# Gathered attention of one token tile: scores as rows of (token, head), float32 keys turned with position at eviction, and VectorE norms of the probabilities

**Profile.** One profiled execution on the slowest core, in us unless ns is written; L12 is line 12 of the kernel. 1 busy time (PEld: TensorE's weight loads), 2 busy tenths in 40 slices (PEclk: granted clock), 3 DMA queues, 4 the chain that ended last, 5 costly groups with the idle time before them and its releaser, 6 DMA issues. The chain is left out here.

```text
span 1184.1 us, 23070 instructions
## 1 busy us (share of the span) xinstructions
PE 965.1 (81%) x8624; PEld 563.3 (48%) x8624; DVE 802.6 (68%) x1627; ACT 657.0 (55%) x1676; POOL 269.7 (23%) x198
## 2 busy tenths in 40 slices
PE   3788979688688987878769897978976889796895
PEld 2253452467335344356633534436762353534673
DVE  3645879498453697859827289786973539885985
ACT  1365557466436565747544656565663654674674
POOL 0322640000042372000103247000102307500000
PEclk9999989899689999889979998898978999987997
DMA  8010000774001010167301001037620100016650
GB/s 295 1 32 9 19 21 33 126 125 72 9 9 25 9 24 20 53 131 124 47 8 28 6 10 24 20 93 126 110 26 7 32 1 19 16 32 141 116 82 8
DMA packets 236477, 61.91 MB, mean 52 GB/s; under 512 B 221152, under 2 KB 231904, under 8 KB 236000
## 3 DMA queue, kind: packets, MB, share of 16 engines
q1 hardware_dynamic: 236352, 60.28, 25.2%
HBM read 45.45 MB, written 7.47 MB: 45 GB/s over the span
## 5 line engine op out<-in xcount | busy, mean ns | idle before, releaser
L2037 DVE TENSOR_REDUCE xnT<-PS 32x64 f32<-32x192 f32 x256 | 90.8, 355 | 35.8 <-ACT V L1914 32.6
L1663 PE MATMUL PS<-onehot,CX 128*96 128x512 bf16 x320 | 87.5, 407 | 32.4 <-DVE onehot L2012 28.5
L1898 ACT ACTIVATE KC<-PS 96x1024 bf16<-96x1024 f32 x64 | 65.0, 1016 | 59.0 <-PE PS L1663 58.9
L800 ACT ACTIVATE S<-PS,nmax 128x128 f32<-128x128 f32 x256 | 89.9, 396 | 13.1 <-DVE nmax L1036 13.1
L1883 POOL TENSOR_TENSOR SC<-SC,jrec 128x1280 f32<-128x1280 f32 x12 | 28.9, 2409 | 289.9 <-DVE jrec L2069 289.9
L1673 PE MATMUL PS<-onehot,XR 128*96 128x128 bf16 x1280 | 86.9, 225 | 1.1 <-DVE KR L2020 1.0
L1673 PEld LDWEIGHTS PS<-onehot,XR 128*96 128x96 bf16 x1280 | 80.6, 128 | 10.6 <-DVE KR L2020 7.4
L788 ACT ACTIVATE sq<-PS 128x512 f32<-128x512 f32 x64 | 38.1, 595 | 81.1 <-PE PS L448 60.5
L715 POOL TENSOR_TENSOR S<-S,rrec 128x1024 f32<-128x1024 f32 x32 | 60.7, 1896 | 78.3 <-DVE rrec L1041 78.2
L1701 PE MATMUL PS<-q3c,KC 96*128 96x128 bf16 x512 | 62.8, 227 | 14.7 <-DVE xnT L2037 11.7
L447 PE MATMUL PS<-hT,wts 128*128 128x512 f32 x128 | 70.3, 632 | 5.1 <-ACT hT L778 4.0
(11 more groups left out here) (246 smaller groups left out, 2278.2 us busy)
## 6 DMA issues: line engine op xcount, KB each, us to landing
q3c<-q_scratch SPq DMA_DIRECT2D x96, 96.0 KB, 3.3
q3r<-q_scratch SPq DMA_DIRECT2D x96, 96.0 KB, 3.7
idxb<-idx_scratch SPq DMA_DIRECT2D x32, 256.0 KB, 3.7
xn<-idx_scratch SPq DMA_DIRECT2D x32, 256.0 KB, 4.5
v<-v SPq DMA_DIRECT2D x56, 128.0 KB, 2.3
q_scratch<-q3s SPq DMA_DIRECT2D x16, 384.0 KB, 2.8
consts<-consts_dram SPq DMA_DIRECT2D x1, 2691.5 KB, 9.0
wts<-weights_dram SPq DMA_DIRECT2D x1, 2560.0 KB, 20.0
```

What stands on the lines that cost most here:

```text
L800: last = op(S[:, i, h, :], reg[:, h // 4, (h % 4) * P:(h % 4 + 1) * P], ACT.Exp, bias=nmax[:, i, h:h + 1], accum_out=rsum[:, i, h:h + 1])
L1663: last = mm(k.Z[0:96, e, :], k.CX[:, j, :], onehot[:, n % 2, j, e * 512:(e + 1) * 512], start=(j == 0), stop=(j == i))
L1898: op(KC[:, i % 2, :, :].rearrange("p t (g r) -> p t g r", g=GR)[:, :, :, q * RB:(q + 1) * RB], k.Z[0:96, :, :].rearrange("p a (r g t) -> p ...
L2037: last = ve.tensor_reduce(SN[32 * g:32 * g + 32, :, 8 * o:8 * o + 8].rearrange("p h t -> p t h"), part, AX.X, ALU.add)
```

**Starting point.**

| | us |
|---|---|
| launch, median of 3 (lowest, highest) | 1182.34 (1177.84, 1189.58) |
| span of the profiled execution | 1184.1 |
| PE busy / DVE busy / ACT busy / POOL busy | 965.1 / 802.6 / 657.0 / 269.7 |
| chain of work that ended last | L1830, L2012, L2037 and L1933 at 1% each |

**Computes.**

```python
c_kv = x @ W_dkv                                   # 32 wide
_, idx = jax.lax.top_k(I, kk)                      # kk = 96: a local window of 64, and 32 far tokens
key_c = (c_kv @ W_uk)[bi, idx]...                  # value likewise from W_uv
kr_sel = (x @ W_kr)[bi, idx]                       # 32 wide
query_r = _pope(c_q @ W_qr, angles_q)              # softplus, then turned by position
key_r = _pope(kr_sel, angles_k)                    # angle by the key's RANK 0..95 in the list
scores = (q_c . k_c + q_r . key_r) * scale         # 8 heads
attn = softmax(scores); out = (attn . v) @ W_out
```

**Patch.**

1. `attend`: one gather makes content latent and rope magnitude (both latent and softplus are now split in three parts in `CX`, once per pass, in `project`) in 24 matmuls of 32 output columns per source tile, spread over four quarters of the array; ScalarE evicts the content, and VectorE multiplies the magnitudes by the cosine and the sine of the rank while evicting (`KA`, `KS`, float32). `XR` and its work in `bridge` are gone.
2. Scores have a row for every (token, head) of 16 tokens. `local_scores`, a mask matmul and `far_scores` add into one PSUM region of four banks, so `take_scores`, `mask_local` and the join by transposes are gone; the softmax reads PSUM. Far scores are 96 small matmuls per tile; a row has 128 local and 128 far columns (four tokens' keys, three of them masked).
3. `turn_values` transposes gathered content for the values, and `spread_blocks` is gone. VectorE norms the probabilities of all four tiles (`join_norm`); GpSimd did three of them.
4. `bridge`: queries stay float32 in SBUF in the quarter layout (no split, no trip through DRAM; one swap of halves by DMA).
5. The pass loop is unrolled in Python, the semaphores count on, and the explicit barriers and semaphore clears are gone.

```diff
 # attend, tensor engine
-                for e in range(2):
-                    for j in range(i + 1):
-                        last = mm(k.Z[0:96, e, :], k.CX[:, j, :], onehot[:, n % 2, j, e * 512:(e + 1) * 512],
-                                  start=(j == 0), stop=(j == i))
...
-                for r in range(RB):
-                    for j in range(i + 1):
-                        last = mm(k.Y[0:96, r // 4, (r % 4) * P:(r % 4 + 1) * P], k.XR[:, j, q * RB + r, :],
-                                  onehot[:, n % 2, j, r * P:(r + 1) * P], start=(j == 0), stop=(j == i))
+            def gather(n):
...
+                for j in range(i + 1):
+                    hot = onehot[:, n % 2, j, :].rearrange("p (n q t) -> p q n t", q=4, t=16)
+                    for part in range(3):
+                        for kind in range(2):
+                            for q in range(4):
+                                last = mm(bank[quarter(q), kind * 256:(kind + 1) * 256].rearrange("p (n t) -> p n t", t=16),
+                                          k.CX[:, j, part, kind * 32:(kind + 1) * 32], hot[:, q, :, :],
+                                          start=(j + part + kind == 0), stop=(j == i and part == 2), skip_group_check=True)
...
+                for q in range(4):
+                    mm(k.PS[:, q, :], C("sel")[:, q * 64:(q + 1) * 64].bitcast(BF), mask, start=True, stop=False, skip_group_check=True)
+                for query, key in ((k.qc, k.kc4), (k.qb, k.kb4)):
                     for w in range(NW_T):
...
+                        for q in range(4):
+                            mm(S4[:, q, w, 0:SLOTS], query[quarter(q), 16 * n:16 * n + 16, :].rearrange("p t h -> p (t h)"),
+                               key[quarter(q), WIN * n:WIN * n + SLOTS], start=False, stop=False, skip_group_check=True)
...
+                for m, (query, key) in enumerate(((k.qc, KC), (k.qa, KA), (k.qs, KS))):
+                    for w in range(NW_T):
+                        for u in range(4):
+                            t0 = 16 * (NW_T * i + w) + 4 * u
+                            for q in range(4):
+                                last = mm(S4[quarter(u), q, w, SLOTS:],
+                                          query[quarter(q), t0:t0 + 4, :].rearrange("p t h -> p (t h)"),
+                                          key[quarter(q), i % 2, 4 * w + u, :, :].rearrange("p g r -> p (g r)"),
+                                          start=False, stop=(m == 2), skip_group_check=True)
...
+                for u in range(4):
+                    last = nc.tensor.transpose(bank[:, tile(u)], KC[:, i % 2, 4 * w + u, :, :].rearrange("p g r -> p (g r)"),
+                                               C("ident"))
...
 # attend, ScalarE: evictions and exponentials
+                op(kept(KC, n), by_token(gathered(n)[:, 0:256]), ACT.Copy).then_inc(a.kept_content.sem, 1)
...
+                for q in range(4):
+                    for w in range(NW_T):
+                        last = op(SC[:, i % 2, q, w, :], S4[:, q, w, :], ACT.Exp, bias=bias[:, i % 2, q, w:w + 1], scale=SCALE,
+                                  accum_out=rsum[:, i % 2, q, w:w + 1])
...
 # attend, VectorE
+                for K, trig, signal in ((KA, 0, a.kept_cosine), (KS, 1, (a.kept_sine0, a.kept_sine1)[n % 2])):
+                    table = k.C2("tab_r", FAR)[:, trig, q * RB:(q + 1) * RB].unsqueeze(1).unsqueeze(1).broadcast_to([P, 8, GR, RB])
+                    ve.tensor_tensor(kept(K, n), by_token(gathered(n)[:, 256:512]), table, ALU.mult).then_inc(signal.sem, 1)
...
+                ve.tensor_reduce(nmax[:, i % 2, :, :], S4, AX.X, ALU.max, negate=True).then_inc(a.jmax_ready.sem, 1)
...
+            def join_norm(i, e):
+                dve.wait_ge(*a.jrecip_ready(b, i + 1))
+                part = SC[:, i % 2, 2 * e:2 * e + 2, :, :].rearrange("p q w s -> p (q w) s")
+                scale = rrec[:, i % 2, 2 * e:2 * e + 2, :].rearrange("p q w -> p (q w)")
+                ve.tensor_tensor(part, part, scale.unsqueeze(2).broadcast_to([P, 4, COLS]), ALU.mult).then_inc(a.jnormed.sem, 1)
...
 # attend, order of the tensor engine, first two tiles (one score region: local_scores waits for the exponentials of the tile before)
+            far_scores(0)
+            gather(5)
+            gather(6)
+            gather(7)
+            probs_T(0, 0)
+            probs_T(0, 1)
             local_scores(1)
...
+            far_scores(1)
+            gather(8)
             weigh(0)
+            gather(9)
             project_out(0)
+            turn_back(0)
+            gather(10)
+            probs_T(1, 0)
...
 # bridge
+            def into_quarters(bank, weight, c):
+                for h in range(4):
+                    for q in range(4):
+                        last = mm(bank[32 * q:32 * q + 32, h * P:(h + 1) * P].rearrange("p (n t) -> p n t", t=16),
+                                  weight[:, (4 * c + h) * 32:(4 * c + h + 1) * 32], quarters[:, q, :, :], start=True, stop=True)
...
 # build
-        with nc.Fori(0, B) as b:
+        for b in range(B):
...
-                nc.all_engine_barrier()
```

More of the change, by code:

```diff
@@ L62, in layout @@
     r = Columns()
-    for name, width in (("rot_c", FAR * 32), ("rot_s", FAR * 32)):
+    for name, width in (("sel", 2 * P), ("mask_a", 3 * P)):
         r.add(name, width)
@@ L111, in constants @@
     th = theta[p % HALF]
[L112 to L115, removed]
+    col = np.arange(P)
+    pos = (WIN * (col // 16) + col % 16)[None, :] + 16 * (p // 32)[:, None]
+    for name, q, way in (("tab_a", np.arange(L)[None, :], sgn), ("tab_q", pos, sgn),
+                         ("tab_b", np.where(pos < WIN, pos, 2 * pos - (WIN - 1)), sgn),
+                         ("tab_r", WIN + np.arange(FAR)[None, :], -sgn)):
+        put(name + "_c", np.cos(th[:, None] * q))
+        put(name + "_s", np.sin(th[:, None] * q) * way[:, None])
     m, s = (p % WIN)[:, None], np.arange(SLOTS)[None, :]
@@ L128, in constants @@
     put("ident_bf", packed(np.eye(P)))
-    put("neg_bf", packed(-np.eye(P)))
-    put("mask_a", np.where(al, 0.0, NEG))
-    put("mask_a0", np.where(np.where(first, s >= WIN, al), 0.0, NEG))
+    row = np.arange(P) // HEADS
+    put("sel", packed(np.concatenate([p[:, None] == 16 * q + row[None, :] for q in range(4)], 1)))
+    own = np.arange(P)[None, :] // FAR == p[:, None] % GR
+    later = np.concatenate([np.where(al, 0.0, NEG), np.where(own, 0.0, NEG)], 1)
+    early = np.concatenate([np.where(np.broadcast_to(s >= WIN, al.shape), 0.0, NEG), np.where(own, 0.0, NEG)], 1)
+    put("mask_a", packed(np.concatenate([early, later, later], 1)))
     put("far_mask", np.where(p[None, :] <= p[:, None], 0.0, NEG))
@@ L162, in __init__, with start @@
         self.full, self.jobs, self.read = full, {}, None
-    def start(self, pe, job, read, count):
-        assert job not in self.jobs, job
-        self.jobs[job] = len(self.jobs) + 1
+    def start(self, pe, b, job, read, count):
+        assert (b, job) not in self.jobs, (b, job)
+        self.jobs[b, job] = len(self.jobs) + 1
         if self.read:
             pe.wait_ge(*self.read)
-        self.read = (read, count)
-    def more(self, job):
-        self.jobs[job] = len(self.jobs) + 1
@@ L176, in nth, with more, __init__, __call__ @@
-    def nth(self, job):
-        return self.jobs[job]
+        self.read = read(b, count)
+    def more(self, b, job):
+        self.jobs[b, job] = len(self.jobs) + 1
+    def nth(self, b, job):
+        return self.jobs[b, job]
+class Signal:
+    def __init__(self, sem, a_pass):
+        self.sem, self.a_pass = sem, a_pass
+    def __call__(self, b, count):
+        return self.sem, b * self.a_pass + count
 class Signals:
     def __init__(self, make):
[L185 to L297, removed]
-        self.next_var = sem("next_var")
-        self.next_logvar = sem("next_logvar")
-        self.next_rstd = sem("next_rstd")
-        group = self.of_stores
-        self.out_stored0 = sem("out_stored0")
-        self.out_stored1 = sem("out_stored1")
@@ new lines, in sem @@
+        def sem(name, a_pass):
+            return Signal(make(name), a_pass)
+        self.x_kept = sem("x_kept", 1)
+        self.dve_step = make("dve_step")
+        self.xnT_ready = sem("xnT_ready", 1)
+        self.qi_ready = sem("qi_ready", 1)
+        self.ki_ready = sem("ki_ready", 1)
+        self.relu_ready = sem("relu_ready", 8)
+        self.pool_sum = sem("pool_sum", 9)
+        self.score_ready = sem("score_ready", 3)
+        self.far_idx_kept = sem("far_idx_kept", 3)
+        self.far_idx_ready = sem("far_idx_ready", 1)
@@ new lines, in __init__ @@
+        self.hn_ready = sem("hn_ready", 2)
+        self.gelu_ready = sem("gelu_ready", 6)
+        self.hid_ready = sem("hid_ready", 6)
+        self.x2_ready = sem("x2_ready", 2)
+        self.latent_queries = sem("latent_queries", 1)
+        self.latent_keys = sem("latent_keys", 1)
+        self.latents_kept = sem("latents_kept", 1)
```

(279 more changed lines are left out.)

1220 lines of the change are left out of this document (495 added, 725 removed).

**After the run.** The kernel now needs 4.5% more time.

The launch takes 1,234.7 us (median of 4, 1,231.8 to 1,240.3) against 1,182.1 us: 1.045 times as long, 95% interval 1.040 to 1.050. The change is slower by about 53 us, where 67 us less was forecast. The profiled execution of the kernel after is 1,230.0 us long.

What follows compares the result with a forecast made beforehand. No engine was taken to be full where the change acts. Attend 8, bridge 8 and barriers 1 us make 17 us a pass, 68 over four: 1182 - 68 = 1114 us; predicted 1,115 us, range 1,060 to 1,175 us.

Steps and rivals of the forecast that it cites:

- Attend would shrink by about 8 us a pass: Attend, per pass: less work on VectorE, ScalarE and PE, the gain cut by a longer softmax chain; about 8 us less.
- the longer chain of maximum, exponentials and norm: Softmax in attend: about 9.5 us after each far_scores, with too little work to fill it in the first tiles.
- The sizes of the new instructions: Attend: maxima about 2.3 us a tile, eight norms about 9, 32 turned evictions about 13, content evictions about 6 us.
- The gather's four quarters overlap, which saves 10 us a pass: PE in attend: 1,536 in place of 2,048 columns per source tile, about 10 us less; transposes give back about 8.
- the route to a slower kernel that was named: Gather quarters in attend do not overlap: PE bound at about 165 us, launch about 1,360 us; slower by over 1%: 0.12.
- The bridge would shrink by about 8 us a pass: Bridge: rank table, bfloat16 splits and DRAM trip go; about 26 of some 35 us is left, about 8 us less.
- Barriers and clears, about 1 us a pass: Explicit barriers and semaphore clears: their removal gives about 1 us a pass.
- The norms on VectorE: VectorE in attend gains eight norms, about 9 us a pass, while its total falls from 78 to about 62 us.

**Why the prediction was wrong.**

The main cause of the 53 us: the engines' fixed orders in attend serialise the output of a tile behind the softmax of the next. ScalarE evicts the attention output (3.6 us) only behind eight exponentials, VectorE makes the gate product only behind two norms, and the tensor engine has the output projection (`project_out`) and the transpose that turns its gated result back (`turn_back`) in front of gathers that are ready. In the last attend it waits 31 us on these two, against 7 us in the kernel before; over the whole run it is 125.8 us against 25.2 us. With the same instructions merely reordered on the three engines, so that the output path goes ahead of the next tile's exponentials and norms and a gather fills the wait, the kernel took 1,169.2 us in place of 1,234.7 us, below the 1,182.1 us of the kernel before. That is more than the whole loss. The kernel before has the output eviction of the first tile ahead of the next exponentials, and gathers between the output projection and the transpose back.

Two smaller reorderings and one move of work took back less, and each shortened these two waits by about what the launch gained:

| kernel | launch, us | the two waits over the run, us |
|---|---|---|
| before the change | 1,182.1 | 25.2 |
| after the change | 1,234.7 | 125.8 |
| two gathers ahead of the output projection | 1,210.7 | 101.6 |
| output eviction ahead of the next tile's exponentials | 1,200.5 | 94.5 |
| norms of three tiles back on GpSimd | 1,217.1 | 106.4 |
| reordered on all three engines | 1,169.2 | 32.1 |

In the last row the two waits fell by 94 us and the launch by 65 us: the wait of the transposes of the probabilities for VectorE's norms grew from 3.9 to 42.6 us.

Point by point:

- **Attend would shrink by about 8 us a pass.** This step failed: over the four passes attend grew from 440.5 to 533.8 us, 23 us a pass, and in the last pass from 111 to 137.6 us. The prediction saw the longer chain of maximum, exponentials and norm (about 9.5 us; its parts add up to 8.7 us in the trace) and too little work to fill it, but let it only reduce the gain. It gave nothing for what else stood behind that chain in each engine's order, which is the output path of the tile before. Moving the output eviction ahead of the exponentials alone gave 34 us, and moving two gathers ahead of the output projection alone gave 24 us.
- **The sizes of the new instructions.** Right. Maxima took 2.29 us (forecast 2.3), norms 9.4 us a pass (forecast 9), turned evictions 13.4 us (forecast 13), content evictions 6.2 us (forecast 6). VectorE's busy time came even lower than forecast, 49.5 in place of 62 us. None of this showed in the time: VectorE was idle for 88 of the 137.6 us.
- **The gather's four quarters overlap, which saves 10 us a pass.** Right that they overlap: 96 matmuls of 256 columns take 2.8 us in an undisturbed stretch, 29 ns each. So the route to a slower kernel that was named did not happen. (Its sum was low: 86 us less the 44 us of the old gathers plus 132 us is 174 us, not 165 us.) The gathers were busy 144.2 us over the run, against 174.4 us before, 7.5 us less a pass. They and the other small matmuls also brought stops that wait for nothing in the profile, 31 us over the run against 0.7 us. The prediction had no term for them, and the reordered kernel keeps them.
- **The bridge would shrink by about 8 us a pass.** About right: 36.3 to 30.0 us in the last pass, 36.3 to 27.2 us in the first. About 2.3 us of each is a shorter wait at the boundary to attend (2.6 to 0.3 us), not less work.
- **Barriers and clears, about 1 us a pass.** Too small: at the pass boundary the tensor engine sat idle 5.3 to 5.6 us before the first transposes of a pass and now 1.1 to 1.7 us. The stage `project`, left out of the sum, changed nothing over the run: from the first transposes to the start of the bridge the four passes take 542.2 and 542.4 us.
- **The norms on VectorE.** Part of the loss, by their place: with the norms of three tiles back on GpSimd and nothing else changed the kernel took 1,217.1 us, 18 us less. The wait for the gated result fell from 7.7 to 2.9 us in the last attend, and the wait for the evicted output stayed at 23.9 us. With all norms on VectorE but behind the output path, the kernel is faster than before the change.

The reordered kernel still misses the forecast of 1,115 us by 54 us. Its last attend is 116.3 us, against 103 us forecast and 111 us in the kernel before, so what it gains comes from the bridge and the boundaries. In that attend the transposes of the probabilities wait 10.3 us for norms, and gathers and far scores stop 9.3 us for issue, that is, with nothing to wait for in the profile. So the attend term was mis-sized apart from the order. Whether the added stops come from the unrolled loop, from the many small matmuls or from both stays open: no run changed either.

The waits also slow the tensor engine down. The granted clock and the busy time of two gathers of equal size for the last tile, `gather(14)` and `gather(15)` (columns: stretch, length, PE busy, clock, DMA share, GB/s):

```profile
1185.20:1190.50 5.30, 5.30 (x98) 0.50 0.06 15
1191.50:1194.30 2.80, 2.80 (x98) 1.00 0.02 6
```

The first comes right behind waits of 6.0 and 2.8 us and runs at half of full speed, the 1.2 GHz level, the second at 2.4 GHz: 2.5 us lost on one gather. This is in line with the Trainium skill, "TensorE: Matmul & The Clock Gate", section "What's actually happening", by which throttled is the default state and activity releases it. The mean granted clock of the last attend is 0.79, and 0.94 with the order changed, but the last pass is the extreme one: the others have 0.83 to 0.84 and 0.87 to 0.90. Over the four attends the tensor engine is busy 337.4 us in the kernel after and 332.2 us in the reordered one, while their time falls from 533.8 to 465.8 us. So the busy time, where the clock acts, is about 5 us of the gain, and the rest is idle time.

**What to carry to other kernels.**

When a change lengthens one dependent chain in a kernel with hand-written orders, list for each engine everything that stands behind the chain, and ask of each item whether its inputs were ready before. Less busy time on an engine that nothing waits for buys nothing. Before a restructured stage is judged, its slots have to be placed anew: here the order alone was worth 65 us, more than the distance between the two kernels.

**What was not expected of the hardware.**

Long runs of small matmuls on the tensor engine show idle stretches that wait for nothing else in the profile. In `far_scores` of tile 0 in the last pass:

```profile
1107.74 0.58 PE L1527 MATMUL PS<-KS,qs 32*32 32x128 f32 x19
1110.96 0.87 PE L1527 MATMUL PS<-KS,qs 32*32 32x128 f32 x41 [2.63 <-issue]
```

192 matmul instructions with as many weight loads take about 2.7 us without such a stop. Over the run the gathers, `far_scores` and the value matmuls of the kernel after lose 31 us to issue (13.7, 12.7 and 5.0 us); in the kernel before, the same three kinds of work lost 0.7 us. The instruction queue moved 1.80 MB in 110 packets, against 1.21 MB in 74 before, 16 KB each. The Trainium skill, "Runtime: NRT & Kernel Launch", section "Instruction fetch mechanics", says that instructions are refilled in blocks of 16 KiB and that the cost of a boundary is mostly hidden. The block size agrees with the packets. That these 29 stops, up to 2.6 us each, are refills was not tested; if they are, the cost is not hidden here.
